# Two of a step's four weightings moved into the next step of a graph-attention edge loop

**Profiler page.** One profiled execution on the slowest core, in us unless ns is written; L12 is line 12 of the kernel. 1 busy time (PEld: TensorE's weight loads), 2 busy tenths in 40 slices (PEclk: granted clock), 3 DMA queues, 4 the chain that ended last, 5 costly groups with the idle time before them and its releaser, 6 DMA issues. The chain is left out here.

```text
span 3415.6 us, 45593 instructions
## 1 busy us (share of the span) xinstructions
PE 2351.6 (69%) x8886; PEld 1600.0 (47%) x8886; DVE 2325.5 (68%) x3523; ACT 1003.7 (29%) x3079; POOL 2052.0 (60%) x2041
## 2 busy tenths in 40 slices
PE   1600177777777777777777777777777564349997
PEld 1400055555455544555455554555554343128887
DVE  6689677777777777777777777777776554452223
ACT  3600033333333333333333333333332221242332
POOL 2320277777777777777777777777777452526000
PEclk9855578888888888888888888888887676559999
DMA  8211255555555555555555555555557884210000
GB/s 259 88 53 39 60 156 162 161 161 162 161 160 163 161 159 158 161 159 165 153 153 157 162 161 160 161 162 162 161 161 141 109 115 64 78 41 7 18 19 32
DMA packets 322416, 437.60 MB, mean 128 GB/s; under 512 B 115526, under 2 KB 257832, under 8 KB 322132
## 3 DMA queue, kind: packets, MB, share of 16 engines
q0 software_dynamic: 90000, 262.14, 31.6%
q1 hardware_dynamic: 231540, 174.91, 17.2%
q10 hardware_dynamic: 848, 0.26, 0.0%
HBM read 351.33 MB, written 85.74 MB: 128 GB/s over the span
## 5 line engine op out<-in xcount | busy, mean ns | idle before, releaser
L856 POOL DMA_INDIRECT src_in<-t_node_rows,rec_in x1760 | 1834.4, 1042 | 619.5 <-issue 511.0
L904 PE MATMUL p_sum<-weighted,hot 128*128 128x264 f32 x3520 | 1036.7, 458 | 18.9 <-DVE weighted L1077 15.2
L904 PEld LDWEIGHTS p_sum<-weighted,hot 128*128 128x128 f32 x3520 | 805.3, 233 | 273.8 <-issue 97.7
L1032 DVE SCALAR_TENSOR_TENSOR prod<-p_enc,near 128x512 f32<-128x512 f32 x880 | 560.5, 676 | 53.0 <-ACT near L963 52.3
L871 PE MATMUL p_pick<-ident,hot 128*128 128x128 f32 x440 | 156.2, 355 | 601.3 <-ACT hot L947 597.4
L1036 DVE TENSOR_REDUCE dots<-prod 128x32 f32<-128x1024 f32 x440 | 536.8, 1220 | 15.1
L1077 DVE TENSOR_TENSOR weighted<-src_in,weighted 128x1024 f32<-128x1024 f32 x440 | 520.4, 1223 | 0.4 <-ACT weighted L969 0.4
L885 PE MATMUL p_pick<-win,hotT 128*128 128x272 f32 x880 | 404.6, 550 | 23.2 <-DMA win<-t_node_rows 23.2
L871 PEld LDWEIGHTS p_pick<-ident,hot 128*128 128x128 f32 x440 | 66.5, 151 | 731.1 <-ACT hot L947 708.4
L1044 DVE TENSOR_TENSOR raw<-dots,src_in 128x128 f32<-128x128 f32 x110 | 32.1, 292 | 549.7 <-DMA src_in<-t_node_rows,rec_in 549.6
L982 ACT COPY sums<-p_sum 128x264 f32<-128x264 f32 x440 | 166.8, 379 | 777.8 <-PE p_sum L904 777.8
(11 more groups left out here) (293 smaller groups left out, 1741.0 us busy)
## 6 DMA issues: line engine op xcount, KB each, us to landing
win<-t_node_rows SPq DMA_DIRECT2D x440, 136.0 KB
t_block_sums<-sums SPq DMA_DIRECT2D x110, 528.0 KB, 3.8
src_in<-t_node_rows,rec_in POOLq DMA_INDIRECT x1760, 2.8
attrT<-t_block_attr SPq DMA_DIRECT2D x330, 36.0 KB
flags_in<-t_block_flags SPq DMA_DIRECT2D x440, 4.0 KB
t_node_rows<-out_rows SPq DMA_DIRECT2D x49, 136.0 KB, 1.7
x<-in_x SPq DMA_DIRECT2D x4, 1536.0 KB, 26.9
out_x<-x SPq DMA_DIRECT2D x48, 128.0 KB
```

The lines of the kernel that those rows point to most:

```text
L856: pool.indirect_dma_start(src[:, q.par, b, k, :], None, scr["rows"], bass.IndirectOffsetOnAxis(ap=rec_i[:, q.par, b, k:k + 1], axis=0)).th ...
L904: last = nc.tensor.matmul(p_sum[b % 2][:, 0:ROW], hot[:, q.par, b, :], weighted[:, b, k, :], start=(k == 0), stop=(k == W - 1))
L1032: nc.vector.scalar_tensor_tensor(prod[:, b % 2, 2 * half:2 * half + 2, :], p_enc[(PAIRS * b + half) % len(p_enc)][:, :, :], 0.0, near[:, q ...
```

**Old kernel.**

| what | value |
|---|---|
| time, median of 3 runs | 3417.5 us (3413.85 to 3429.46) |
| profiled execution, own time | 3417.36 us |
| its span | 3415.6 us |
| TensorE (PE) busy | 2351.6 us, 69% |
| VectorE (DVE) busy | 2325.5 us, 68% |
| GpSimd (POOL) busy | 2052.0 us, 60% |
| ScalarE (ACT) busy | 1003.7 us, 29% |
| granted TensorE clock, mean | 0.79 |

**Task.**

```python
h = (layernorm(x) @ W.T).reshape(n, H, D)                 # n 6250, H 8, D 32
h_src, h_dst = h[src], h[dst]                             # edges sorted by dst
alpha = (h_src * a_src).sum(-1) + (h_dst * a_dst).sum(-1)
enc = relu(edge_attr @ edge_W.T + edge_b).reshape(-1, H, D)
alpha = leaky_relu(alpha + (enc * h_dst).sum(-1), 0.2)
attn = segment_softmax(alpha, dst)
x = x + segment_sum(h_src * attn[..., None], dst) + bias
...
x = x + ffn(layernorm(x))                                 # routed, top 2 of 8 experts
```

**Change tried.** The weightings of a step's blocks 2 and 3 (`weigh` on VectorE) move into the next step, each behind the products of one block, so that each of the four stands alone behind one `front`. The sums of these blocks on TensorE (`add_up`) and their evacuations on ScalarE (`move_sums`) move into the next step as well. SyncE issues the loads of a step ahead of the store of the step before, and ScalarE makes a block's `hot` ahead of an evacuation and copies `hotT` and `near` behind it.

```diff
@@ -819,9 +819,9 @@
                 load_flags(q)
 
             def body(q):
+                load(q.next().next())
                 if q.since(1):
                     store(q.prev())
-                load(q.next().next())
 
             def last():
                 for k in (STEPS - 2, STEPS - 1, STEPS):
@@ -905,26 +905,30 @@
                 last.then_inc(s["summed"], 1)
 
             def body(q, ahead=2):
-                n = q.next()
-                h = Q // 2
+
+                n, before = q.next(), q.prev()
                 turn_rows(q)
                 if ahead:
-                    for b in range(1, h):
-                        front(n, b)
+                    front(n, 1)
+                if q.since(1):
+                    add_up(before, 2)
                 turn_back(q)
                 if ahead:
-                    for b in range(h, Q):
-                        front(n, b)
-                for b in range(h):
-                    add_up(q, b)
+                    front(n, 2)
+                if q.since(1):
+                    add_up(before, 3)
+                if ahead:
+                    front(n, 3)
+                add_up(q, 0)
                 if ahead > 1:
                     front(n.next(), 0)
-                for b in range(h, Q):
-                    add_up(q, b)
+                add_up(q, 1)
 
             def last():
                 body(straight(STEPS - 2), 1)
                 body(straight(STEPS - 1), 0)
+                for b in range(2, Q):
+                    add_up(straight(STEPS - 1), b)
 
             for b in range(Q):
                 front(straight(0), b)
@@ -987,33 +991,40 @@
                 move_near(q, b)
 
             def body(q, ahead=2):
-                n = q.next()
-                h = Q // 2
+                n, before = q.next(), q.prev()
                 if ahead:
                     make_hot(n, 1)
                 if q.since(1):
-                    move_sums(q.prev(), Q - 1)
+                    move_sums(before, 1)
                 if ahead:
                     move_hotT(n, 1)
                     move_near(n, 1)
-                    for b in range(2, h + 1):
-                        front(n, b)
+                    make_hot(n, 2)
+                if q.since(1):
+                    move_sums(before, 2)
                 keep_tops(q)
+                if ahead:
+                    move_hotT(n, 2)
+                    move_near(n, 2)
+                    make_hot(n, 3)
                 weights(q)
+                if q.since(1):
+                    move_sums(before, 3)
                 if ahead:
-                    for b in range(h + 1, Q):
-                        front(n, b)
-                for b in range(h):
-                    move_sums(q, b)
+                    move_hotT(n, 3)
+                    move_near(n, 3)
                 if ahead > 1:
-                    front(n.next(), 0)
-                for b in range(h, Q - 1):
-                    move_sums(q, b)
+                    make_hot(n.next(), 0)
+                move_sums(q, 0)
+                if ahead > 1:
+                    move_hotT(n.next(), 0)
+                    move_near(n.next(), 0)
 
             def last():
                 body(straight(STEPS - 2), 1)
                 body(straight(STEPS - 1), 0)
-                move_sums(straight(STEPS - 1), Q - 1)
+                for b in range(1, Q):
+                    move_sums(straight(STEPS - 1), b)
                 act.wait_ge(s["tops_kept"], STEPS)
 
             for b in range(Q):
@@ -1078,31 +1089,31 @@
                                         spread(weighted[:, b, :, D:ROW], HD), ALU.mult).then_inc(s["weighted"], 1)
 
             def body(q, ahead=True):
-                n = q.next()
-                h = Q // 4
+
+                n, before = q.next(), q.prev()
                 scores(q)
                 if ahead:
-                    for b in range(h):
-                        front(n, b)
+                    front(n, 0)
+                if q.since(1):
+                    weigh(before, 2)
                 scan(q)
                 if ahead:
-                    for b in range(h, 2 * h):
-                        front(n, b)
+                    front(n, 1)
+                if q.since(1):
+                    weigh(before, 3)
                 fall(q)
                 if ahead:
-                    for b in range(2 * h, 3 * h):
-                        front(n, b)
-                for b in range(2 * h):
-                    weigh(q, b)
+                    front(n, 2)
+                weigh(q, 0)
                 if ahead:
-                    for b in range(3 * h, Q):
-                        front(n, b)
-                for b in range(2 * h, Q):
-                    weigh(q, b)
+                    front(n, 3)
+                weigh(q, 1)
 
             def last():
                 body(straight(STEPS - 2))
                 body(straight(STEPS - 1), False)
+                for b in range(2, Q):
+                    weigh(straight(STEPS - 1), b)
 
             nc.vector.memset(attrT[:, :, :, :], 1.0).then_inc(s["ones_set"], 1)
             nc.vector.memset(flags[:, :, :], 0.0).then_inc(s["ones_set"], 1)
```

More of the change, by code:

```diff
@@ L766, in loop @@
             last()
-        assert STEPS % RING == 0
+        assert STEPS % RING == 0 and Q == 4
         def base_of(engine, q, b):
```

**Outcome.** New time over old: 1.0057, so slower.

The changed kernel takes 3439.63 us (median of 26 executions, 3407.82 to 3466.77), the kernel before 3417.84 us (median of 26, 3407.99 to 3429.46). The ratio is 1.0057, 95% interval 1.0039 to 1.0075: slower by 13 to 26 us, which is small but clear of no change. Single executions now spread over 59 us instead of 21 us. The profiled execution of the changed kernel took 3463.23 us, so its trace shows one of the long ones, and executions as long as this are left out of the ratio, though not of the medians.

What follows compares the result with a forecast made beforehand. The prediction took GpSimd's gathers as the edge loop's limit: stalls at weightings rise from 1.7 to 2.2 us a step, 110 x 0.5 = +55 us, less a little for the first and last steps, giving 3467 us, range 3395 to 3535.

Steps and rivals of the forecast that it cites:

- GpSimd as the limit: Edge loop, 1000 to 2000 us: 737 gathers (777.0 us) and the gaps ahead (224.6 us) fill the whole window.
- The new waits fit into VectorE's slack: VectorE: spared waits and new waits for the hot matrices fit into its 4.7 us a step of waiting for gathers.
- Four lone weightings cost 0.55 us each, 2.2 us a step instead of 1.7 us: Edge loop: each lone 1.18 us weighting almost always catches a gather, one every 1.25 us; pairs had cost 1.7 us a step.
- the forecast 0.5 us: Edge loop: added stall per step from taking the weighting pairs apart; 110 x 0.5 = +55 us.
- the waits that the change spares: TensorE and ScalarE: the waits spared there only fall into VectorE's 4.7 us of slack a step.
- Removes no work: Whole change: it removes no work, only takes the pairs of weightings apart.
- The strongest way to the other side: Edge loop: two of four weightings fall between gather starts, stalls drop to 1.0 us a step, near 3340 us; faster had 0.18.

**Why the prediction had the mechanism right and the size too large.**

**The cause of the slowdown.** GpSimd's gathers set the pace of the edge loop, before and after: 16 gathers a step, each at least 0.95 us and 0.30 us behind the last, 20.0 us in all. A weighting on VectorE that reads two tensors from SBUF holds up a gather that begins during it, until that instruction ends. The change put the weightings apart, and each now holds up gathers by itself. In the profiled execution, over a hundred steps of the loop, the gathers grew by 50.0 us together and the steps by 50.1 us; the span grew by 46 us. For the median, 22 us up, the same cause is inferred, since no execution near it was traced. With weightings of the same length that read one tensor (a copy of the gathered rows, the multiplication by the weights left out), the changed kernel's gathers took 949 ns instead of 1082 ns between 1000 and 2000 us, and the kernel 3260.89 us; with each weighting cut into two instructions, and nothing left out, they took 986 ns and the kernel 3322.68 us. Gathers that began while VectorE read one tensor from SBUF, in products and reductions, took 0.96 us at most in the changed kernel's trace. The Trainium skill, page SBUF — State Buffer, section Who interferes with whom, says that a VectorE instruction with two SBUF inputs contends with a GpSimd instruction that reads SBUF; the trace agrees, with 1082 ns against 949 ns a gather for two inputs and for one.

**GpSimd as the limit: right.** In the window from 1000 to 2000 us the changed kernel's gathers and the gaps ahead of them fill 1000.1 us, the whole window.

**The new waits fit into VectorE's slack: right for the sum.** ScalarE's one-hot matrices (`hot`) wait 821.5 us for the moved sums between 500 and 2500 us, and VectorE waits 115.2 us for the destination rows (`near`) in 1000 us, yet VectorE still waits 2.6 us a step for the last gather, instead of 4.7 us. The wait of `hot` was still 820.1 us with the one-input copy, where the time had fallen to 3260.89 us. In two of the hundred steps VectorE no longer waits for a gather.

**Four lone weightings cost 0.55 us each, 2.2 us a step instead of 1.7 us: the step that failed.** The median lies within the forecast range, but it is up by only 22 us where 50 us were forecast, about 0.2 us a step instead of 0.5 us. The 0.55 us was a mean over chance positions of weightings and gathers, and two things are wrong with it.

First, by the prediction's own durations such a mean is smaller. A gather that starts u us into a weighting of 1.18 us ends 0.86 us behind it and would have taken 0.95 us anyway, so it loses 1.18 - u + 0.86 - 0.95 us, at most 1.09 us. With a gather every 1.25 us that is 1.09 x 1.09 / (2 x 1.25) = 0.48 us in the mean, an estimate; 0.55 us is what comes out when the rest of the weighting is counted whole (1.18 x 1.18 / 2.5 = 0.56 us). Four times 0.48 us is 1.9 us a step, 0.2 us more than 1.7 us, or 110 x 0.2 = 22 us.

Second, the positions are not chance. A hold fixes where the next gathers begin, and VectorE's instructions follow in a set order. In the profiled execution the second weighting of a step (block 3) costs 0.6 to 0.7 us in nearly every step; the first mostly 0.2 or 0.9 us, the last mostly 0.0 or 0.7 us; only the third takes all values from 0 to 1.0 us. This gives two patterns of steps: one of two steps, 22.25 us in the mean, where the forecast 0.5 us is lost, and one of three steps, 21.62 us, which costs nothing against the 21.6 us of the kernel before.

In the three traced executions, mostly of the pattern of two, the four weightings cost 0.50, 0.65, 0.63 and 0.30 us in the mean, from the first of a step to the last, 2.1 us together, and these executions took 3461 to 3468 us. That 0.55 us and 3467 us fit them is luck: the price was too high for chance positions, and the positions there are dearer than chance ones. That the corrected price gives the median's 22 us is not shown to be more than luck either.

What makes other executions shorter stays open. A hundred steps times the difference of the patterns, 0.63 us, is 63 us, about the 59 us over which single executions spread, so a mixture would give a median between the two. But that short executions have more of the pattern of three is not shown, and the traced executions are no fair sample: all three took 3461 us or more, while only 4 of the 26 timed ones did. The mean granted TensorE clock goes with the time as well, from 0.796 in the execution of 3466.77 us to 0.810 in that of 3407.82 us. But within the three traces it does not tell the patterns apart: stretches with shorter steps have 0.81 to 0.85, the long stretches of the other pattern 0.82. Whether the clock sets the pattern, through VectorE's waits for `near`, or follows it, no run shows.

**The gain that stays hidden.** The new order takes waits out of VectorE's path. With the one-input copy in place of the weightings the old order took 3303.33 us at 20.5 us a step, and VectorE never waited for a gather; the new order took 3260.89 us at 20.1 us. With the real weightings the gathers need 21.7 to 22.2 us, so the gain is hidden, as the prediction said of the waits that the change spares. "Removes no work" was right, but the change frees time which a remedy against the holds makes usable.

**The strongest way to the other side** was that two weightings would fall between the gathers' beginnings, for 3340 us. In three steps near the start of the loop two of the four cost 0.3 us or less each, but the other two brought the sum to 1.3 to 1.7 us.

**What to carry to other kernels.**

When a GpSimd gather queue is the limit, look in the timeline for gathers that are longer than the others and at what VectorE runs at their start; here the length and the position of single two-input instructions counted, not VectorE's busy share. Price a hold as the held duration less the usual one, not as the whole rest of the instruction that holds. Shorter instructions bound each hold: halving them gave 3322.68 us where reordering gave 3439.63 us. Where holds lock the phase of two engines, do not trust a mean over chance positions; follow one step from hold to hold. Here more than one repeating pattern came of it, beside a wider spread of times. And before a trace is taken for the median, see where its own time lies among the others.

**What the hardware showed that was not expected.**

Only the beginning of a gather is sensitive: one that began 0.12 us ahead of a weighting took 0.95 us, one that began 0.20 us into it 1.84 us; the 60 that began up to 0.26 us ahead of one took 0.95 us at most. A held gather ends 0.82 us behind the weighting wherever it began in it. Even VectorE's 0.3 us instruction that makes the scores, and reads one SBUF tensor as both inputs, lengthened 38 of the 56 gathers that began in it to 1.00 us or more, at most 1.07 us. The gather does not slow the weighting (1216 ns beside stretched gathers, 1210 ns as the one-input copy). Halving the instruction cut the holds by more than half, from 2.15 to 0.62 us a step.
